# A 12-layer encoder stage: attention products with the values on 32x32 tiles of TensorE, and a new order of the work around them

**Trace summary.** One profiled execution on the slowest core, in us unless ns is written; L12 is line 12 of the kernel. 1 busy time (PEld: TensorE's weight loads), 2 busy tenths in 40 slices (PEclk: granted clock), 3 DMA queues, 4 the chain that ended last, 5 costly groups with the idle time before them and its releaser, 6 DMA issues. The chain is left out here.

```text
span 2742.4 us, 30918 instructions
## 1 busy us (share of the span) xinstructions
PE 2188.2 (80%) x10340; PEld 1410.9 (51%) x10340; DVE 1553.6 (57%) x2609; ACT 918.0 (33%) x1568; POOL 753.3 (27%) x598
## 2 busy tenths in 40 slices
PE   6845745667463999998768999999999999997396
PEld 5722212222122566666645767667676767665275
DVE  3759789697885211111134667666676767665332
ACT  3033332333320311110005465554646455552010
POOL 0015253152532000000013344343535344342101
PEclk9977868778685999998687999999999999998598
DMA  5000000000002477774111011100111011100494
GB/s 163 1 26 0 0 0 0 0 0 0 0 0 72 126 221 219 217 218 128 37 36 35 1 36 36 36 26 10 36 35 36 1 36 36 36 1 1 133 256 144
DMA packets 56922, 164.00 MB, mean 60 GB/s; under 512 B 13430, under 2 KB 30058, under 8 KB 56074
## 3 DMA queue, kind: packets, MB, share of 16 engines
q1 hardware_dynamic: 56042, 160.97, 20.6%
q0 software_dynamic: 768, 1.57, 0.2%
HBM read 153.27 MB, written 9.24 MB: 59 GB/s over the span
## 5 line engine op out<-in xcount | busy, mean ns | idle before, releaser
L629 PE MATMUL mam_y<-s_mam_hc,s_kept_ident 128*128 128x512 f32 x384 | 252.6, 813 | 185.0 <-DVE s_mam_hc L734 185.0
L726 DVE TENSOR_TENSOR_SCAN s_mam_state<-s_mam_da,s_mam_dbu 128x1536 f32<-128x1536 f32 x64 | 328.5, 5138 | 34.2 <-POOL s_mam_dbu L480 29.1
L480 POOL TENSOR_TENSOR s_mam_dbu<-s_mam_dtu,s_mam_b 128x1536 f32<-128x1536 f32 x64 | 240.0, 3757 | 354.6 <-ACT s_mam_b L552 277.4
L1579 PE MATMUL enc_g<-s_enc_h1T,s_enc_w 96*128 96x512 f32 x576 | 259.9, 602 | 1.0 <-ACT s_enc_h1T L1408 1.0
L629 PEld LDWEIGHTS mam_y<-s_mam_hc,s_kept_ident 128*128 128x128 f32 x384 | 92.9, 257 | 319.0 <-DVE s_mam_hc L734 218.4
L1363 POOL TENSOR_TENSOR s_enc_var<-s_enc_var,s_enc_neg_half 128x2 f32<-128x2 f32 x96 | 67.4, 703 | 633.9 <-DVE s_enc_var L1698 633.9
L1589 PE MATMUL enc_g<-s_enc_w,s_enc_gT 128*128 128x192 f32 x1152 | 203.0, 330 | 15.9 <-ACT s_enc_gT L1450 15.9
L1589 PEld LDWEIGHTS enc_g<-s_enc_w,s_enc_gT 128*128 128x128 f32 x1152 | 185.6, 190 | 19.2 <-issue 19.2
L1515 PE MATMUL enc_g<-s_enc_hT,s_enc_w_qkv 96*96 96x512 f32 x384 | 173.5, 606 | 16.6 <-ACT s_enc_hT L1408 13.6
L1579 PEld LDWEIGHTS enc_g<-s_enc_h1T,s_enc_w 96*128 96x128 f32 x576 | 107.9, 192 | 125.2 <-issue 125.2
L1358 POOL TENSOR_SCALAR s_enc_kbd<-s_enc_kT,s_kept_head_rows 96x512 f32<-96x512 f32 x96 | 166.0, 1742 | 12.3 <-ACT s_enc_kT L1416 12.3
(11 more groups left out here) (309 smaller groups left out, 3897.3 us busy)
## 6 DMA issues: line engine op xcount, KB each, us to landing
s_ffn_w<-ffn_w SPq DMA_DIRECT2D x128, 576.0 KB, 3.9
s_enc_w<-enc_w SPq DMA_DIRECT2D x24, 576.0 KB, 8.5
s_moe_wi<-moe_wi SPq DMA_DIRECT2D x23, 576.0 KB, 5.8
s_moe_wo<-moe_wo SPq DMA_DIRECT2D x23, 576.0 KB, 6.0
s_tok_x<-x_grid SPq DMA_DIRECT2D x6, 1296.0 KB, 12.1
s_enc_rows<-enc_rows SPq DMA_DIRECT2D x12, 576.0 KB, 6.6
s_enc_w_qkv<-enc_w_qkv SPq DMA_DIRECT2D x12, 432.0 KB, 3.5
ffn_y_scratch<-s_ffn_y SPq DMA_DIRECT2D x64, 48.0 KB, 3.4
```

Source lines behind the costliest of these rows:

```text
L480: nc.gpsimd.tensor_tensor(dbu[j][:, :, :], dtu[:, :, :], b_sb[j][:, :].unsqueeze(1).broadcast_to([P, CI, HTOK]), ALU.mult).then_inc(dbu_re ...
L629: mm = nc.tensor.matmul(y_bank[c][:, :], kept.ident[:, :], hc[j][:, c, :], start=first, stop=last)
L726: nc.vector.tensor_tensor_scan(state[j][:, :, :].rearrange("p c t -> p (c t)"), da[j][:, :, :].rearrange("p c t -> p (c t)"), dbu[j][:, :, ...
L1579: mm = nc.tensor.matmul(ring.bank(use)[:, :], w_1[f // 2 % 2][:, j, m * P:(m + 1) * P], h1T[:, j, :], start=(j == 0), stop=(j == 1))
```

**Timings so far.**

- Time, median of 3 runs: 2746.8 us (2745.49 to 2746.95)
- Profiled execution: its own time, its span: 2744.14 us, 2742.4 us
- Mean granted clock of PE over the span: 0.887
- PE busy in 2000 to 2100 us (encoder): 95.93 of 100 us, granted clock 1.00
- VectorE (DVE), ScalarE (ACT), GpSimd (POOL) busy in the same stretch: 68.56, 52.46, 38.55 us

**Reference program.**

```python
D, H, F, NL = 192, 12, 768, 12          # HD = 16
def layer(h, p):
    wq, bq_, wk, bk_, wv, bv_, wo, bo_, g1, be1, w1, bf1, w2, bf2, g2, be2 = p
    r = h
    q = (h @ wq + bq_).reshape(b_, l_, H, HD)
    k = (h @ wk + bk_).reshape(b_, l_, H, HD)
    v = (h @ wv + bv_).reshape(b_, l_, H, HD)
    w = jax.nn.softmax(SCALE * jnp.einsum('blhd,bmhd->bhlm', q, k), axis=-1)
    o = jnp.einsum('bhlm,bmhd->blhd', w, v).reshape(b_, l_, d_)
    h = _ln(r + (o @ wo + bo_), g1, be1)
    ff = jax.nn.gelu(h @ w1 + bf1, approximate=False) @ w2 + bf2
    return (_ln(h + ff, g2, be2), None)
```

**Patch.** The values become plain copies (`vt`, one 128x192 copy per tile where there were four 32x192 copies), and the zeroed `vx` with its setup goes. The product with the values becomes, per tile and per pair of heads, four products of 32 keys x 32 channels, one for each image pair, each in its own 32x32 tile of the PE array. ACT runs its six gelus one after another, then the four exponentials, and the table load that was written by hand at the head of a pass goes. PE's order moves with it: all six FFN-in products before the scores, two FFN-out products before the first product with the values, and the output projections all at the end of the pass; DVE's order of FFN statistics moves by one. In the diff, `...` marks lines left out (names of semaphores).

```diff
@@ -1269,7 +1269,7 @@
         kT = sb("enc_kT", [HD2, 2, HTOK])
 
         kbd = sb("enc_kbd", [HD2 + TPI, 2, HC, HTOK])
-        vx = [sb(f"enc_vx{i}", [P, HP, BP, PAIR]) for i in range(HT)]
+        vt = [sb(f"enc_v{i}", [P, D]) for i in range(HT)]
         pr = [sb(f"enc_p{i}", [P, HEADS, PAIR]) for i in range(HT)]
         pT = [sb(f"enc_pT{i}", [P, HEADS, PAIR]) for i in range(HT)]
         mx = sb("enc_mx", [P, HT, HEADS])
@@ -1291,18 +1291,18 @@
             plan += [("v", k, u) for u in range(2) if mine]
             plan += [("f", f, m) for m in range(FC) if p]
             plan += [("g", f, t) for t in range(HT) if p]
-            plan += [("ot", k, 0), ("o", k, 0), ("o", k, 1), ("ot", k, 1)] if mine else []
+            plan += [("ot", k, 0)] if mine else []
             plan += [("t2", f + 2, m) for m in range(2) if p and f + 2 < NJ]
-            plan += [("o", k, 2), ("o", k, 3)] if mine else []
+            plan += [("ot", k, 1)] + [("o", k, t) for t in range(HT)] if mine else []
...
@@ -1342,9 +1342,7 @@
         def _(pool):
             step = Steps(pool, pool_steps)
             nc.gpsimd.memset(half[:, :], -0.5).then_inc(setup, 1)
-            for i in range(HT):
-                nc.gpsimd.memset(vx[i][:, :, :, :], 0.0).then_inc(setup, 1)
-            pool.wait_ge(setup, 1 + HT)
+            pool.wait_ge(setup, 1)
             pool.wait_ge(bo_in, 16)
             for g in range(2):
                 for u in range(2):
@@ -1431,13 +1429,9 @@
             def values(k, t):
                 use = ("v", k, t // 2)
                 ring.wait_full(act, use)
-                src = ring.bank(use)[:, (t % 2) * D:(t % 2 + 1) * D].rearrange("p (h d) -> p h d", d=PAIR)
-                for b in range(BP):
-                    at = slice(b * PAIR, (b + 1) * PAIR)
-                    ins = nc.scalar.copy(vx[t][at, :, b, :], src[at, :, :])
-                    ins.then_inc(vx_ready, 1)
+                nc.scalar.copy(vt[t][:, :], ring.bank(use)[:, (t % 2) * D:(t % 2 + 1) * D]).then_inc(v_ready, 1)
                 if t % 2:
-                    act.wait_ge(vx_ready, BP * (HT * k + t + 1))
+                    act.wait_ge(v_ready, HT * k + t + 1)
                     act.sem_inc(ring.free(use), 1)
 
             def exponent(k, t):
@@ -1459,14 +1453,12 @@
                 act.sem_inc(ring.free(use), 1)
 
             weights_in(act, 0)
-            act.wait_ge(setup, 1 + HT)
             for k in range(2):
                 for m in range(2):
                     gain(("t2", k, m), hT[:, k % 2, :, :], c_n[0], hT_ready)
             for p in range(NJ + 1):
                 k, f = p, p - 1
                 if k < NJ:
-                    nc.scalar.preload_act_table(ACT.Exp)
                     keys(k)
                     masks(k)
                     queries(k)
@@ -1477,21 +1469,18 @@
                     for t in range(HT):
                         values(k, t)
                 if f >= 0:
-                    for m in range(FC // 2):
+                    for m in range(FC):
                         gelu(f, m)
                 if k < NJ:
                     for t in range(HT):
                         exponent(k, t)
-                if f >= 0:
-                    for m in range(FC // 2, FC):
-                        gelu(f, m)
-                if k < NJ:
                     attended(k, 0)
-                    attended(k, 1)
                 if f >= 0 and f + 2 < NJ:
                     weights_in(act, f + 2)
                     for m in range(2):
                         gain(("t2", f + 2, m), hT[:, f % 2, :, :], c_n[(f + 2) // 2 % 2], hT_ready)
+                if k < NJ:
+                    attended(k, 1)
 
         @block.tensor
         def _(pe):
@@ -1544,12 +1533,14 @@
 
             def pv(k, t):
                 n = HT * k + t
-                pe.wait_ge(vx_ready, BP * (n + 1))
+                pe.wait_ge(v_ready, n + 1)
                 pe.wait_ge(pt_ready, n + 1)
                 need(pe, pv_read, n - 1)
                 for h in range(HP):
-                    mm = nc.tensor.matmul(o_bank[n % 2][:, h * 2 * PAIR:(h + 1) * 2 * PAIR], vx[t][:, h, :, :].rearrange("p b d -> p (b d)"),
-                                          pT[t][:, 2 * h:2 * h + 2, :].rearrange("p h q -> p (h q)"), start=True, stop=True)
+                    for b in range(BP):
+                        at = slice(b * PAIR, (b + 1) * PAIR)
+                        mm = nc.tensor.matmul(o_bank[n % 2][at, h * 2 * PAIR:(h + 1) * 2 * PAIR], vt[t][at, h * PAIR:(h + 1) * PAIR],
+                                              pT[t][at, 2 * h:2 * h + 2, :].rearrange("p h q -> p (h q)"), start=True, stop=True)
                 mm.then_inc(pv_full, 1)
 
             def turn_o(k, u):
@@ -1592,7 +1583,6 @@
             for k in range(2):
                 turn_norm("t2", k, k, None, 0)
             pe.wait_ge(mask_set, 6)
-            pe.wait_ge(setup, 1 + HT)
             for p in range(NJ + 1):
                 k, f = p, p - 1
                 first, last = p == 0, p == NJ
@@ -1603,32 +1593,32 @@
                 if not last:
                     values(k)
                 if not first:
-                    for m in range(FC // 2):
+                    for m in range(FC):
                         ffn_in(f, m)
                 if not last:
                     for t in range(HT):
                         scores(k, t)
                 if not first:
-                    for m in range(FC // 2, FC):
-                        ffn_in(f, m)
-                for t in range(HT - 1):
-                    if not last:
-                        pv(k, t)
-                    if not first:
-                        ffn_out(f, t)
+                    ffn_out(f, 0)
+                    ffn_out(f, 1)
+                if not last:
+                    pv(k, 0)
                 if not first:
-                    ffn_out(f, HT - 1)
+                    ffn_out(f, 2)
                 if not last:
+                    pv(k, 1)
+                if not first:
+                    ffn_out(f, 3)
+                if not last:
+                    pv(k, 2)
                     turn_o(k, 0)
-                    pv(k, HT - 1)
-                    out_proj(k, 0)
-                    out_proj(k, 1)
-                    turn_o(k, 1)
+                    pv(k, 3)
                 if not first and f + 2 < NJ:
                     turn_norm("t2", f + 2, f, n2_ready, HT * f)
                 if not last:
-                    out_proj(k, 2)
-                    out_proj(k, 3)
+                    turn_o(k, 1)
+                    for t in range(HT):
+                        out_proj(k, t)
 
         @block.vector
         def _(dve):
@@ -1730,21 +1720,23 @@
                     inverse(k, 0)
                     probs(k, 3)
                     inverse(k, 1)
+                if f >= 0:
+                    stats(f, 0, False)
+                if k < NJ:
                     attended(k, 0)
                     inverse(k, 2)
                 if f >= 0:
-                    stats(f, 0, False)
+                    stats(f, 1, False)
                 if k < NJ:
                     attended(k, 1)
                     inverse(k, 3)
                 if f >= 0:
-                    stats(f, 1, False)
+                    stats(f, 2, False)
+                    normed(f, 0, False)
+                    normed(f, 1, False)
                 if k < NJ:
                     attended(k, 2)
                 if f >= 0:
-                    stats(f, 2, False)
-                    normed(f, 0, False)
-                    normed(f, 1, False)
                     stats(f, 3, False)
                 if k < NJ:
                     attended(k, 3)
```

More of the change, by code:

```diff
@@ L1302, in encoder @@
         setup, mask_set = sem("enc_setup"), sem("enc_mask_set")
-        hT_ready, h1T_ready, k_ready, kbd_dve, kbd_pool, kbd_act, s_full, sub_done, exp_done, pt_ready, vx_ready, pv_full, pv_read, on_ready, oT_ready, gT_ready = (
+        hT_ready, h1T_ready, k_ready, kbd_dve, kbd_pool, kbd_act, s_full, sub_done, exp_done, pt_ready, v_ready, pv_full, pv_read, on_ready, oT_ready, gT_ready = (
             sem(f"enc_{n}") for n in ("hT_ready", "h1T_ready", "k_ready", "kbd_dve", "kbd_pool", "kbd_act", "s_full", "sub_done", "exp_done", "pt_ready",
-                                      "vx_ready", "pv_full", "pv_read", "on_ready", "oT_ready", "gT_ready"))
+                                      "v_ready", "pv_full", "pv_read", "on_ready", "oT_ready", "gT_ready"))
         n1_ready, n2_ready, var1_ready, var2_ready, rstd1_ready, rstd2_ready, r1_ready, r2_ready = (
```

**Forecast.** PE was taken to bound the encoder, busy 95.93 of 100 us. Gelu wait -15, products with the values +36 and the wait for DVE +26 made +47 us, so 2794 us; predicted 2790 us, range 2725 to 2850.

**After the run.** Change in run time: +1.3%.

The changed kernel takes 2783.1 us (median of 4 runs, 2780.47 to 2785.16) beside 2746.88 us for the kernel before: ratio 1.0132, 95% interval 1.0114 to 1.0149. It is slower by 36 us. The profiled execution has a span of 2778.7 us and a mean granted clock of 0.874 (before: 2742.4 us and 0.887). The granted clock is the share of its full speed that PE was given.

A forecast was written before the change was run, and what follows sets the result against it.

The forecast's parts named there:

- a wait for DVE at the end of the pass: Transposes of the normalised FFN output, directly behind the last product with the values: PE waits 1.2 us on 22 passes, 26 us lost.
- the largest term: Products with the values, 48 small records a tile: 1.65 us, or 0.37 us more on 96 tiles, 36 us lost.
- products and gelus together: Products with the values, 36 us lost, and the first FFN-out product's wait for its gelus, about 15 us saved.
- two bounds: Products with the values: 2.37 us a tile at the scores' cost per record, 0.79 us if cost fell wholly with columns.
- The wait of the first FFN-out product for its gelus: First FFN-out product: PE's 0.65 us wait a pass should go with the scores ahead of it, about 15 us saved.
- ACT's savings count only at that one wait: Fewer value copies and table loads on ACT count only where PE waits for ACT: the first FFN-out product, 0.65 us a pass.
- The way to the other side: Products with the values: four 32x32 tiles run wholly at once, 0.79 us a tile, saving 47 us, giving 2711 us; faster 0.25.

**Why the prediction was right, and where its terms were not.**

The forecast was slower, 2790 us in 2725 to 2850; measured were 2783.1 us against 2746.88. The direction was right, and a wait for DVE at the end of the pass was foreseen. That the number came so near is luck: the largest term had the wrong sign, and losses that were too small or not in the sum made up for it. Of the 47 us that its sum lost, 36 were a cost of the new products, and these saved time.

The main cause of the outcome is the new order of the work, not the new form of the products. With the plain copies and the 32x32 products alone, all orders as before, the kernel took 2706.3 us beside 2749.93 for the kernel before, ratio 0.9852 (0.9833 to 0.987): a gain of 41 us by the ratio, 44 by the medians. The changed order on top loses it and 36 us more. Per pass, from scores to scores, the usual length in each kernel:

| Step | pass, us | difference |
|---|---|---|
| Kernel before | 44.02 | |
| Plain copies and 32x32 products alone | 42.18 | -1.84 |
| and the new order except at the end of the pass on PE and ACT | 43.10 | +0.92 |
| and the new end of the pass, where PE's clock holds | 44.69 | +1.59 |
| The whole change, mean of 22 passes | 45.53 | +0.84 |

The last line is PE's clock. In the three kernels with the small products PE is busy for 40.6 to 40.8 us of a pass as long as the clock holds, so the two lines above it, 2.51 us, are not work but standstill: above all the wait for DVE, which is nothing with the tiles alone, 0.92 us in one place and 0.29 in another with the end of the pass put back as before on PE and ACT, and 2.54 us in the whole change. The sum, +1.51 us on 22 passes, is 33 of the 36.3 us between the two spans; 5.0 us of the rest are there before the encoder's first scores (1456.92 and 1461.91 us), and 2 us come back behind its last ones. Over the 22 passes the prediction had 21 us lost by products and gelus together and 26 us by the wait for DVE; measured are 40 us gained, 55 us lost by standstill and 18 us by the clock.

The new products with the values were to cost 0.37 us a tile more, 36 us in all. This is wrong in sign: the cost fell from 1.28 to 0.81 us a tile. The prediction had two bounds, the cost per record of the scores (2.37 us a tile) and that cost scaled by streamed columns (0.79 us), and chose 1.65 us between them on the view that the loads and the issue of 48 records would weigh. They did not: 17 ns a record, all but the lower bound. Not all of the 0.47 us is kept: the FFN-out product that runs up to the next small products takes 2.14 us where it took 2.01 us (2012.55 to 2014.69; before, 2041.68 to 2043.69). The Trainium skill, "TensorEngine Tiling (Array Packing)", section "Tiling Modes", "Key Properties", says that changing the tiling mode drains TensorE; the 0.13 us here agrees with that, though no run isolated it.

The transposes of the normalised FFN output were to wait 1.2 us for DVE on 22 passes. Here the mechanism was right and the size was half: the wait is 2.54 us. (The terms given for it, 0.58 + 0.36 + 0.67 less 0.3, come to 1.3.) The prediction counted DVE's work behind the last product with the values as if DVE were free then. It was not. Moving all FFN-in products ahead of the scores and the output projections behind the transposes left PE 16.6 us from the scores to the point where it stands still (2003.67 to 2020.25; before, 25.4 us to the first transpose, 2027.04 to 2052.45). DVE, without a gap from its first work on these scores, had the first of its last two normalisations ready only after 19.1 us (2022.79), and the difference is the wait. Changing the order of three blocks on DVE alone cut the wait to 1.67 us and took 26 us off the time; putting back the end of the pass on PE and ACT gave 2725.41 us. The new order with the old products was not run. An estimate from these times: with four tiles 0.47 us slower each, PE would come to the wait 1.9 us later and, if DVE came no later for it, stand there for some 0.7 us, so part of what the order loses is time that the small products had just saved.

What the prediction left out is the clock. Behind the standstill PE was granted 0.54 of its clock for 6.7 us in the pass from 2003.67 us, the clock fell in 17 of 22 passes, and the average pass lost 0.84 us by it, about 18 us in all. With the end of the pass put back the clock was 1.00 in all of them, with the small products still in.

The wait of the first FFN-out product for its gelus was to go with the new order and save 15 us. It went, but the new order was not needed for it. With the plain copies and small products alone it went too, because ACT reaches the load of the exponentials' table 0.81 us after the start of the scores where it took 2.50 us. That ACT's savings count only at that one wait fits the runs.

The way to the other side that was named, the four tiles wholly at once at 0.79 us each, is all but what the products did, at 0.81 us. By the prediction's own sum the time would then have been 2711 us. It still came out slower because the wait was twice its size and cost the clock; that part of "slower" was not foreseen.

Left open: which part of the new order at the front of the pass (FFN-in ahead of the scores, the gelus in one run, DVE's statistics one place earlier) makes the wait of 0.92 us. How the gain of the tiles alone divides was read from the timelines and not isolated by a run: in one pass the four stretches from a product with the values to what follows are shorter by 1.17, 0.48, 0.47 and 0.20 us, and the four groups of work ahead of these products longer by 0.41 us together. Some 0.7 us of the first is the wait for the gelus; in the last, PE waits 0.21 us for ACT.

**What to carry to other kernels.**

When one engine's fixed order is changed, add up, from a common starting point to the next place where they meet, what each engine has to do; the wait there is the difference of the two sums, not the latency of the last few steps. A product made faster in front of such a meeting point only brings its engine to the wait sooner, unless other ready work stands behind it. Judge a change that carries two ideas by its halves: here one half alone was worth over 40 us, and the other, on top of it, lost nearly twice that.

**What the runs showed of the hardware that was not expected.**

Products of 32 keys by 32 channels with 64 streamed columns, on four tiles of the array along its diagonal, start every 17 ns on average (48 records in 0.81 us, float32), the weight loads included, where the full-width ones with the same columns started every 107 ns (12 in 1.28 us).

A standstill of 2.54 us was followed by the lower clock in 17 of 22 passes and not in all: the same wait left it at 1.00 in the pass from 1594.36 us and at 0.54 for 6.7 us in the one from 2003.67 us. With the wait cut to 1.67 us by another order on DVE it still fell in 16 of 22. With no wait over 1.1 us, in the run with the end of the pass put back, the clock in the passes was 1.00 throughout.
